# Choosing experts: an earlier exponential, masks by fours, one matching over all tiles, and the values' bias as a matmul

**Trace summary.** How to read it: one execution, slowest core, us unless ns; L and a number is a source line. 1 busy time by engine, 2 the same in 40 slices (tenths; PEclk the granted TensorE clock), 3 DMA queues, 4 the chain that set the end, 5 groups by cost and what they waited for, 6 DMA issues and landing times. The chain is left out here.

```text
span 2309.9 us, 43236 instructions
## 1 busy us (share of the span) xinstructions
PE 1940.3 (84%) x17023; PEld 1247.8 (54%) x17023; DVE 1845.9 (80%) x2860; ACT 1180.9 (51%) x1514; POOL 1032.9 (45%) x890
## 2 busy tenths in 40 slices
PE   2599988999998999999689999756889999987778
PEld 1367777777777777777455555332335555532323
DVE  7699999999999999999387776596865555667883
ACT  1276666666666666666234343410445555553345
POOL 4445666666666666665110000527760000026661
PEclk9899999999999999999899999865999999998998
DMA  5099999999999999999850000217117444622331
GB/s 174 25 163 171 171 173 170 165 162 169 163 168 165 171 161 171 163 172 167 171 205 0 0 0 0 74 55 193 61 24 170 127 124 123 155 65 80 97 90 35
DMA packets 750407, 282.68 MB, mean 122 GB/s; under 512 B 683234, under 2 KB 738582, under 8 KB 748554
## 3 DMA queue, kind: packets, MB, share of 16 engines
q1 hardware_dynamic: 737930, 254.89, 56.1%
q0 software_dynamic: 12288, 25.21, 3.7%
HBM read 82.64 MB, written 46.33 MB: 56 GB/s over the span
## 5 line engine op out<-in xcount | busy, mean ns | idle before, releaser
L646 DVE TENSOR_TENSOR a_rows<-a_probs,a_rows 128x1024 f16<-128x1024 f32 x272 | 535.5, 2008 | 3.4 <-ACT a_rows L693 2.5
L1543 DVE TENSOR_REDUCE s_pmax<-s_MX 128x1 f32<-128x512 f32 (+3 forms) x640 | 365.4, 607 | 181.8 <-PE s_MX L1324 86.9
L685 ACT ACTIVATE a_probs<-a_S,a_negmax 128x1024 f32<-128x1024 f32 (+7 forms) x384 | 316.1, 862 | 327.0 <-DVE a_negmax L631 170.2
L1473 ACT ACTIVATE s_PT<-s_ST 128x1024 f32<-128x1024 f32 (+3 forms) x320 | 278.8, 895 | 359.2 <-PE s_ST L1346 200.0
L563 PE MATMUL a_S<-k_part,acc 128*128 128x512 f16 (+3 forms) x1920 | 386.2, 349 | 11.2 <-POOLq L497 6.5
L582 PE MATMUL a_O<-v_part,x 128*128 128x129 f16 x4368 | 275.3, 224 | 44.1 <-DVE a_out L640 35.3
L1220 POOL DMA_INDIRECT xT<-ye,take x128 | 131.0, 1023 | 402.0 <-DMA ye<-s_res 320.2
L1324 PE MATMUL s_MX<-s_ks,s_qs 102*128 102x512 bf16 (+3 forms) x640 | 228.2, 376 | 96.7 <-DVE s_pmax L1543 76.5
L582 PEld LDWEIGHTS a_O<-v_part,x 128*128 128x128 f16 x4368 | 264.4, 100 | 53.9 <-DVE a_out L640 42.2
L693 ACT CAST a_rows<-a_probs 128x1024 f16<-128x1024 f32 x272 | 271.8, 1048 | 17.3 <-DMA x<-a_rows 10.1
L629 DVE TENSOR_REDUCE a_piecemax<-a_S 128x1 f32<-128x1024 f32 (+7 forms) x256 | 252.7, 987 | 28.9 <-PE a_S L563 18.9
(11 more groups left out here) (200 smaller groups left out, 3211.5 us busy)
## 6 DMA issues: line engine op xcount, KB each, us to landing
xe<-zeros SPq DMA_DIRECT2D x8, 1024.0 KB, 16.0
s_rows<-xe SPq DMA_DIRECT2D x32, 256.0 KB, 3.1
ye<-s_res SPq DMA_DIRECT2D x32, 256.0 KB, 2.2
s_qs<-qd SPq DMA_DIRECT2D x96, 64.0 KB
s_wg<-in_gate SPq DMA_DIRECT2D x32, 192.0 KB, 3.3
s_wu<-in_up SPq DMA_DIRECT2D x32, 192.0 KB, 3.9
s_wd<-in_down SPq DMA_DIRECT2D x32, 192.0 KB, 4.2
s_ks<-kd SPq DMA_DIRECT2D x18, 256.0 KB, 9.1
```

The lines of the kernel that those rows point to most:

```text
L646: v.tensor_tensor(rows[:, n % NR, HALF:], probs[:, n % NP, :], rows[:, n % NR, 0:HALF], ALU.subtract).then_inc(s["rows_low"], 1)
L685: ins = act.activation(probs[:, n % NP, here], S[USE["piece", n] % NS][:, here], ACT.Exp, bias=negmax[:, u % 4, e:e + 1])
L1473: act.activation(PT[:, u % 2, 2 * pr:2 * pr + 2, q0:CH], ST[pr][:, :, q0:CH], ACT.Exp).then_inc(s["exp_done"], 1)
L1543: ins = v.tensor_reduce(pmax[:, j % 2, hd, tt, r:r + 1], MX[n % 2][:, 0:w], AX.X, ALU.max)
```

**Timings so far.**

| what | before |
|---|---|
| median of three runs | 2316.98 us |
| profiled execution / its span | 2312.04 / 2309.9 us |
| busy share of the span: PE, DVE, ACT, POOL | 84%, 80%, 51%, 45% |
| scatter, POOL L1211, share of the chain that ended last | 5% |
| 1472 to 1514 us: busy PE / DVE / ACT / POOL, granted clock | 29.92 / 28.61 / 29.43 / 37.13 us, 0.91 |
| 1514 to 1560 us: the same | 30.14 / 42.85 / 0.00 / 0.00 us, 0.65 |
| one tile's matching: L1105, L1107, L1108, and the values' L1110 | 0.69 + 0.69 + 0.69 + 0.42 us |

**Reference program.**

```python
xn = _layernorm(x, axis=-1)
q, k, v = (proj(Wq, bq), proj(Wk, bk), proj(Wv, bv))      # xn @ W + bias
...
probs = jax.nn.softmax(xf @ router_weight, axis=-1)        # 64 experts
topw, topi = jax.lax.top_k(probs, TOPK)                    # TOPK = 8
topw = topw / topw.sum(axis=-1, keepdims=True)
flat_e = topi.reshape(-1)
order = jnp.argsort(flat_e)
...
pos = jnp.arange(m * TOPK) - starts[se]                    # place in the expert's buffer
valid = pos < CAP                                          # CAP = 128
xe = jnp.zeros((E, CAP, d), x.dtype).at[se, pos].set(xf[tok], mode='drop')
```

**Modification.** The exponential is issued behind projection 1 instead of behind projection 5. The masks are summed within groups of four tiles, and only the sums of whole groups are carried on; TensorE adds the masks of the earlier tiles of its own group. The places are made after projection 12 and clipped to CAP, in bf16. Ids and indices are cast to bf16, and all 16 tiles are compared, multiplied and reduced in one operation each (8192 elements per partition). The values get their bias from a matmul of a row of ones, and ScalarE copies them out after its last `middle`.

```diff
--- before.py
+++ after.py
@@ -917,11 +917,14 @@
         prob, prob2 = sb("prob", [P, NT, E]), sb("prob2", [P, NT, E])
         rmax, rsum = sb("rmax", [P, NT]), sb("rsum1", [P, NT])
         top, idx, idxf = sb("top", [P, NT, TOPK]), sb("idx", [P, NT, TOPK], U32), sb("idxf", [P, NT, TOPK])
-        mask, seen = sb("mask1", [P, NT, E], BF16), sb("seen", [P, NT, E], BF16)
+        mask = sb("mask1", [P, NT, E], BF16)
+        fours, seen = sb("fours", [P, NC, E]), sb("seen", [P, NC, E], BF16)
         before, ones = sb("before", [P, P], BF16), sb("ones_bf", [P, P], BF16)
         beforef, eid = sb("beforef", [P, P]), sb("eid", [P, E])
-        pos = prob
-        hit, hit2 = sb("hit", [P, TOPK, E]), sb("hit2", [P, TOPK, E])
+        eidb, idxb = sb("eidb", [P, E], BF16), sb("idxb", [P, NT, TOPK], BF16)
+        onesf = sb("onesf", [P, P])
+        pos = sb("pos1", [P, NT, E], BF16)
+        hit = sb("hit", [P, NT, TOPK, E], BF16)
         posk, valid = sb("posk", [P, NT, TOPK]), sb("valid", [P, NT, TOPK])
         tk = sb("tk", [P, NT, TOPK])
         TP = [ps(f"TQ{i}", [P, 4, P]) for i in range(2)]
@@ -930,7 +933,7 @@
         VP = ps("VQ", [P, D])
         VALUES = [VP[:], TP[0][:, 0:2, :].rearrange("p a c -> p (a c)")]
         names = ("w_in stat_ready rstd_ready xn_ready turned t_out proj_done p_out v_done v_free logits_done "
-                 "bias_ready shifted exped mask_ready pos_done dve pool qk_out rest_ready mid_ready split_done")
+                 "bias_ready shifted exped mask_ready pos_done dve pool qk_out rest_ready mid_ready split_done ones_set")
         s = {n: sem(n) for n in names.split()}
         block = ctx.enter_context(nc.Block())
 
@@ -960,6 +963,7 @@
         def _(pool):
             pool.memset(mhalf[:], -0.5).then_inc(s["pool"], 1)
             pool.memset(ones[:], 1.0).then_inc(s["pool"], 1)
+            pool.memset(onesf[:], 1.0).then_inc(s["ones_set"], 1)
             pool.wait_ge(s["stat_ready"], NT)
             pool.tensor_scalar(rstd[:], mv[:, :, 1], EPS, None, ALU.add).then_inc(s["pool"], 1)
             pool.wait_ge(s["pool"], 3)
@@ -998,6 +1002,18 @@
                 for j in range(KT):
                     ins = pe.matmul(LP[:, t, :], mem.xT[:, j, P * t:P * (t + 1)], wr[:, j, :], start=(j == 0), stop=(j == KT - 1))
             ins.then_inc(s["logits_done"], 1)
+            def places():
+
+                pe.wait_ge(s["mask_ready"], 1)
+                for t in range(NT):
+                    g, r = t // TPC, t % TPC
+                    ins = pe.matmul(LP[:, t, :], before[:], mask[:, t, :], start=True, stop=(t == 0))
+                    for e in range(r):
+                        ins = pe.matmul(LP[:, t, :], ones[:], mask[:, TPC * g + e, :], start=False, stop=(g == 0 and e == r - 1))
+                    if g:
+                        ins = pe.matmul(LP[:, t, :], ones[:], seen[:, g, :], start=False, stop=True)
+                ins.then_inc(s["pos_done"], 1)
+
             n = 0
             for a, name in enumerate("qk"):
                 for m in range(KT):
@@ -1009,19 +1025,15 @@
                                             start=(j == 0), stop=(j == KT - 1))
                         ins.then_inc(s["proj_done"], 1)
                         n += 1
-
-            pe.wait_ge(s["mask_ready"], 1)
-            for t in range(NT):
-                ins = pe.matmul(LP[:, t, :], before[:], mask[:, t, :], start=True, stop=(t == 0))
-                if t:
-                    ins = pe.matmul(LP[:, t, :], ones[:], seen[:, t, :], start=False, stop=True)
-            ins.then_inc(s["pos_done"], 1)
+                        if n == 13:
+                            places()
+            pe.wait_ge(s["ones_set"], 1)
             for t in range(NT):
                 if t >= 2:
                     pe.wait_ge(s["v_free"], t - 1)
                 for j in range(KT):
-                    ins = pe.matmul(VALUES[t % 2], mem.xT[:, j, P * t:P * (t + 1)], w["v"][:, j, :], start=(j == 0), stop=(j == KT - 1))
-                ins.then_inc(s["v_done"], 1)
+                    pe.matmul(VALUES[t % 2], mem.xT[:, j, P * t:P * (t + 1)], w["v"][:, j, :], start=(j == 0), stop=False)
+                pe.matmul(VALUES[t % 2], onesf[0:1, :], bv[0:1, :], start=False, stop=True).then_inc(s["v_done"], 1)
 
         @block.scalar
         def _(act):
@@ -1051,10 +1063,13 @@
                                bias=bias[:, m:m + 1], scale=scale).then_inc(s["p_out"], 1)
                 if n:
                     middle(n - 1)
-                if n == 5:
+                if n == 1:
                     act.wait_ge(s["shifted"], 1)
                     act.activation(prob[:], prob[:], ACT.Exp).then_inc(s["exped"], 1)
             middle(2 * KT * NC - 1)
+            for t in range(NT):
+                act.wait_ge(s["v_done"], t + 1)
+                act.copy(mem.v1[:, t, :, 0:HD], VALUES[t % 2].rearrange("p (h d) -> p h d", d=HD)).then_inc(s["v_free"], 1)
 
         @block.vector
         def _(v):
@@ -1071,6 +1086,7 @@
                                 ALU.subtract, ALU.mult).then_inc(s["xn_ready"], 1)
             v.wait_ge(s["w_in"], 9 * 16)
             own(v.tensor_copy(before[:], beforef[:]))
+            own(v.tensor_copy(eidb[:], eid[:]))
 
             v.wait_ge(s["logits_done"], 1)
             own(v.tensor_reduce(rmax[:], LP[:], AX.X, ALU.max))
@@ -1090,25 +1106,24 @@
                 own.t.n += 2
             v.wait_ge(s["dve"], own.t.n)
             own(v.tensor_scalar(mask[:], prob2[:], 0.0, None, ALU.is_lt))
-            own(v.tensor_copy(seen[:, 1, :], mask[:, 0, :]))
-            for t in range(2, NT):
-                own(v.tensor_tensor(seen[:, t, :], seen[:, t - 1, :], mask[:, t - 1, :], ALU.add))
+            own(v.tensor_reduce(fours[:], mask[:].rearrange("p (g a) e -> p g e a", a=TPC), AX.X, ALU.add))
+            own(v.tensor_copy(seen[:, 1, :], fours[:, 0, :]))
+            for g in range(2, NC):
+                own(v.tensor_tensor(seen[:, g, :], seen[:, g - 1, :], fours[:, g - 1, :], ALU.add))
             v.sem_inc(s["mask_ready"], 1)
 
+            own(v.tensor_copy(idxb[:], idx[:]))
+            eids = eidb[:].rearrange("p (a b e) -> p a b e", a=1, b=1).broadcast_to([P, NT, TOPK, E])
+            own(v.tensor_tensor(hit[:], eids, idxb[:].rearrange("p t (k a) -> p t k a", a=1).broadcast_to([P, NT, TOPK, E]),
+                                ALU.is_equal))
+            own(v.tensor_copy(idxf[:], idx[:]))
             own(v.tensor_reduce(rsum[:], top[:], AX.X, ALU.add))
             own(v.reciprocal(rsum[:], rsum[:]))
             own(v.tensor_tensor(top[:], top[:], rsum[:].rearrange("p (t a) -> p t a", a=1).broadcast_to([P, NT, TOPK]), ALU.mult))
-            own(v.tensor_copy(idxf[:], idx[:]))
             v.wait_ge(s["pos_done"], 1)
-            own(v.tensor_copy(pos[:], LP[:]))
-            for t in range(NT):
-                own(v.tensor_tensor(hit[:], eid[:].rearrange("p (a e) -> p a e", a=1).broadcast_to([P, TOPK, E]),
-                                    idxf[:, t, :].rearrange("p (k a) -> p k a", a=1).broadcast_to([P, TOPK, E]), ALU.is_equal))
-                own(v.tensor_tensor(hit2[:], hit[:], pos[:, t, :].rearrange("p (a e) -> p a e", a=1).broadcast_to([P, TOPK, E]), ALU.mult))
-                own(v.tensor_reduce(posk[:, t, :], hit2[:], AX.X, ALU.add))
-                v.wait_ge(s["v_done"], t + 1)
-                v.tensor_tensor(mem.v1[:, t, :, 0:HD], VALUES[t % 2].rearrange("p (h d) -> p h d", d=HD),
-                                bv[:].rearrange("p (h d) -> p h d", d=HD), ALU.add).then_inc(s["v_free"], 1)
+            own(v.tensor_scalar(pos[:], LP[:], float(CAP), None, ALU.min))
+            own(v.tensor_tensor(hit[:], hit[:], pos[:].rearrange("p t (a e) -> p t a e", a=1).broadcast_to([P, NT, TOPK, E]), ALU.mult))
+            own(v.tensor_reduce(posk[:], hit[:], AX.X, ALU.add))
 
             own(v.tensor_scalar(valid[:], posk[:], float(CAP), None, ALU.is_lt))
             own(v.tensor_tensor(l1.weight[:], top[:], valid[:], ALU.mult))
```

**After the run.** Change in run time: +0.53%.

The changed kernel takes 2328.4 us (median of six runs, 2325.99 to 2330.8); the kernel before 2315.94 us (six runs, 2313.22 to 2321.39). The ratio is 1.0053, 95% interval 1.0039 to 1.0067: slower by half a per cent, where 2302 us was forecast.

The account below looks back on a forecast made before the run. The prediction took GpSimd, held by VectorE, then the values to bound the stage: ScalarE free at about 1526, plus 18.3 us of values and about 1 us at half clock, ends it at 1545, not 1559.8. Forecast 2302 us, range 2292 to 2309.

Parts of the forecast that it names:

- fourteen tiles of values: End of the stage, after ScalarE is free at about 1526: fourteen value tiles at 1.31 us, together 18.3 us.
- the price of a value tile: Values on TensorE: each tile six passes of half of 0.436 us, 1.31 us.
- the clock's part: Values at the stage's end: about 1 us added for TensorE running at its half clock.
- the way to end slower: Values all at half clock, 37 us, and GpSimd held much longer: stage ends after 1567, 2325 us; slower 0.02.
- the stage's end moves the kernel one for one: Projections and expert choice, about 1444 to 1560 us: scatter follows, no later code changes; 15 us earlier.
- The exponential, to come 8 us earlier: ScalarE reaches the exponential behind projection 1, at about 1478 instead of 1486, 8 us off VectorE's path.
- The masks, summed by fours: VectorE's path: fourteen adds of 13.8 us become a reduction and three small operations, about 3.5 us.
- The matching, in three operations of 8192 elements: VectorE: sixteen rounds, 40 us, become one matching; 8.7 us per operation, 4.4 us for the multiplication at double rate.
- VectorE's two-operand operations holding GpSimd: Comparison at 1497 and multiplication at 1509 hold GpSimd and the projection 8.7 + 4.4 us; ScalarE free at about 1526.

**Why the prediction was wrong.**

**The main cause.** The stage ends with fourteen tiles of values, and they were expected to run at TensorE's full clock but for about 1 us: 18.3 + 1 us. They took 44.6 us (1526.42 to 1571.04), 3.15 us each, at a granted clock of 0.50 from the first to the last. The cause is the added bias matmul that contracts over a single row. It did not bring the clock down: that fell from 1.00 while TensorE stood idle for 6.66 us before these tiles. It kept the clock from coming back. With the same matmul over all 128 rows, and nothing else changed, the clock rose within 5 us, a tile took 1.29 us and the kernel 2302.88 us. Of the 1.86 us per tile between the two, 0.59 us is the change of height (3.15 against 2.56 us for a tile over 128 rows at the same half clock), and 1.27 us the clock (2.56 against 1.29). Over fourteen tiles that is 8 and 18 us, less 2.4 us, mostly while the clock had yet to rise: the 23.6 us by which the fourteen tiles are shorter (21.0 against 44.6 us). Whether one-row matmuls would do the same harm without the idle time ahead of them was not tested; the run that meant to remove it (VectorE's long comparison held back until GpSimd was done) still left 5 us of it, and the clock stayed at 0.50.

**The step that failed** is the price of a value tile, "six passes of half of 0.436 us, 1.31 us" (0.436 us is one record of a projection at full clock, with twice the columns), with the clock's part set at 1 us. The 1.31 us was right for 128 rows (1.29 measured); the 1 us for the clock was too low even there, 2.3 us for the two tiles before it rose (2.72 and 2.20 us instead of 1.29 each). The price was taken from projections of 512 columns over 128 rows and carried over to a matmul over one row, which no line of the trace showed. The half clock was named in the way to end slower, at 37 us and 2325 us, and given almost no chance, 0.02. That way also needed VectorE to hold GpSimd much longer than counted, which did not happen; the pauses did, and were in no term. The profile of before had a warning: its values ran with a mean granted clock of 0.65 between 1514 and 1560 us, most of their matmuls at the slower duration. The forecast gave no reason why that should end. With the bias over 128 rows, or with no bias matmul, it did end; with one row it did not.

**That the stage's end moves the kernel one for one.** Right within about 4 us. The length of the stage fell by 13.3 us with the bias over 128 rows (102.4 against 115.7 us) and the median by 14.9; it rose by 10.3 us in the changed kernel and the median by 12.5; without the bias it fell by 19.3 us and the median by 17.5. The widest gap is with the bias back on VectorE: 15.7 us (100.0 us) and 11.8, from a trace that is 3.4 us faster than the median.

**The exponential, to come 8 us earlier.** Right: the sum behind it starts 8.07 us earlier, counted from the start of the stage, against 8 forecast.

**The masks, summed by fours.** 3.5 us forecast, 4.4 measured (1.95 + 0.20 + 2.20 us, between the mask at 1492.87 and 1497.3).

**The matching, in three operations of 8192 elements.** Right: 8.7 and 4.4 us were forecast for comparison and multiplication; with the comparison held back until GpSimd was idle they took 8.69 and 4.42 us, and the reduction 8.69. Of the two the multiplication alone goes at double rate. The Trainium skill's page "VectorE: DVE Perf Modes", section "Mode 2×_1P — pack two bf16 into one 32-bit read", asks for 16-bit operands with a step of one element, which the repeated index of the comparison does not have; these two durations agree. VectorE ended at 1529.5 instead of 1526. The stage began 1.0 us later, and beside GpSimd comparison and multiplication took 9.54 and 5.12 us; casts and small operations were longer there too (0.97 and 1.06 us for the casts of indices, where the second took 0.23 us once GpSimd was idle).

**VectorE's two-operand operations holding GpSimd, for 13.1 us in all.** Right, also in size. GpSimd's operations of 1.15 us took 9.60 and 5.33 us while VectorE's two-operand operations ran, 12.6 us more than usual, and during the reduction of 8.69 us they took 1.14 again. ScalarE was free for the values at 1526.0 us, as forecast. Holding the comparison back until GpSimd was done gave 11.9 us (2316.46 against 2328.4 us). The Trainium skill's page "SBUF — State Buffer", section "Who interferes with whom", says that whoever takes the shared ports first keeps them for the whole instruction, that an operation of VectorE with two SBUF inputs contends with one of GpSimd that reads SBUF, and that a reduction never does; the three durations agree.

So the forecast of 2302 us was that of a kernel with the bias summed over 128 rows (2302.88 us). That it fits so closely is partly chance: the stage of that kernel fell by 13.3 us where 14.8 were forecast. The changed kernel differs from it only in the rows of the bias matmul and the value of the ones.

**What to carry to other kernels.**

A small matmul slipped between full ones is not priced by its columns alone: one that contracts over fewer rows than its neighbours cost pauses and, here, after an idle time, the clock of the whole sequence. Where a row of ones adds a bias, spread it over all 128 partitions (ones of 1/128 against the bias in every partition): same columns, same sum up to rounding, and 24 to 29 us less here (23.6 by the stages, 25.5 by the medians, 29 by the ratios to before). And when work leaves the busiest engine, look which engine ends the stage then, and at what clock its last matmuls really ran in the trace, not only how busy it was.

**What was new about the hardware.**

- TensorE was busy for 44 us without a gap and stayed at 0.50 (1.2 GHz), with a bias matmul over one row in every tile; with bias matmuls over 128 rows it reached 1.00 before 1530 us, about 5 us after it set out. A busy PE in the profile is no sign of a full clock.
- In the two tiles ahead of the idle time the one-row matmuls did not lower a clock that was up: it was 1.00 from 1518 to 1520 us while one ran, and fell to 0.50 in the 6.66 us in which TensorE then stood idle.
- Matmuls over 1, 32 or 64 rows between matmuls over 128 behaved the same: at the half clock no weight load starts for 0.65 us at every change, and 3.15 us go to a tile instead of 2.56.
- The Trainium skill's page "TensorE: Matmul & The Clock Gate", Part 3, section "The mechanism", says that a weight load overlaps running matmuls "only when row_grp differs" (the group of rows), and beside that names loads that go to a background weight buffer. Here a difference of rows did not help: with 128 rows on both sides the loads of the bias started under the running matmuls (1526.50 us, while four records from 1525.06 lasted 2.08 us), and with 1, 32 or 64 rows against 128 they did not. The measurement decides.
- What it is in such a matmul that keeps the clock down, the pauses or the rows that stand idle, stays open.
